# A GRU and transformer kernel: loops with fixed PSUM banks against one unrolled step list

**Profiler page.** One profiled execution on the slowest core, in us unless ns is written; L12 is line 12 of the kernel. 1 busy time (PEld: TensorE's weight loads), 2 busy tenths in 40 slices (PEclk: granted clock), 3 DMA queues, 4 the chain that ended last, 5 costly groups with the idle time before them and its releaser, 6 DMA issues.

```text
span 3413.8 us, 49807 instructions
## 1 busy us (share of the span) xinstructions
PE 3179.9 (93%) x16912; PEld 2613.6 (77%) x16912; DVE 1780.3 (52%) x3136; ACT 956.3 (28%) x1651; POOL 471.6 (14%) x537
## 2 busy tenths in 40 slices
PE   6999999996999989989999799999998999999799
PEld 5777877775888867878888587788876878888687
DVE  5666667665433455554343645434355463434743
ACT  3333333332232322232222222223222223223221
POOL 1332333220000030020001203000021030000302
PEclk9999999998999999999999999999999999999999
DMA  6111111114011122231111214112112151111212
GB/s 191 32 36 35 36 32 35 35 28 113 27 40 52 53 59 65 78 112 53 41 43 56 65 50 132 52 46 65 52 41 66 55 152 41 32 46 56 68 57 83
DMA packets 130951, 205.77 MB, mean 60 GB/s; under 512 B 24944, under 2 KB 41840, under 8 KB 130800
## 3 DMA queue, kind: packets, MB, share of 16 engines
q1 hardware_dynamic: 113568, 193.64, 18.7%
q10 hardware_dynamic: 17232, 10.14, 1.2%
HBM read 178.30 MB, written 25.43 MB: 60 GB/s over the span
## 4 chain that ended last, share of the span: by engine, by line
PE 34%; issue 27%; DVE 8%; POOL 5%; ACT 1%; DVEq 1%; DMA 0%; POOLq 0%; ACTq 0%; SPq 0%
PE ps_p L1226 16%; PE ps_o L1226 9%; PE ps_v L1226 5%; PE ps_pv L1293 2%; PE ps_s L1278 1%; POOL st L1004 1%; PE ps_pt L1285 1%; DVE v L1135 1%; POOL x L988 1%; DVE pr L1156 1%; POOL st L999 1%; DVE sc L1144 1%; DVE row_sum L1148 1%; ACT ex L1067 1%; POOL rstd L994 1%
## 5 line engine op out<-in xcount | busy, mean ns | idle before, releaser
L1226 PE MATMUL ps_p<-xnT_hi,wq_hi 128*128 128x512 f32 x1024 | 411.2, 402 | 17.6 <-DVE xnT_lo L1212 14.0
L1226 PE MATMUL ps_p<-xnT_lo,wq_hi 128*128 128x512 f32 x1024 | 403.6, 394 | 0.0
L1226 PE MATMUL ps_p<-xnT_hi,wq_lo 128*128 128x512 f32 x1024 | 403.6, 394 | 0.0
L1226 PEld LDWEIGHTS ps_p<-xnT_hi,wq_hi 128*128 128x128 f32 x1024 | 195.3, 191 | 61.4 <-issue 17.8
L1226 PE MATMUL ps_o<-wo_hi,at_hi 128*128 128x512 f32 x512 | 206.8, 404 | 22.9 <-DVE v L1135 18.7
L1226 PEld LDWEIGHTS ps_p<-xnT_hi,wq_lo 128*128 128x128 f32 x1024 | 195.2, 191 | 42.0
L1226 PEld LDWEIGHTS ps_p<-xnT_lo,wq_hi 128*128 128x128 f32 x1024 | 195.8, 191 | 38.8
L981 POOL TENSOR_TENSOR y<-y,gt 128x512 f32<-128x512 f32 x16 | 22.9, 1433 | 1405.5 <-DVE y L1169 1405.5
L1226 PE MATMUL ps_o<-wo_lo,at_hi 128*128 128x512 f32 x512 | 202.7, 396 | 0.0
L1063 ACT ACTIVATE v<-ps_p,f1b 128x512 f32<-128x512 f32 x128 | 88.0, 688 | 409.0 <-PE ps_p L1226 406.7
L1226 PE MATMUL ps_o<-wo_hi,at_lo 128*128 128x512 f32 x512 | 202.3, 395 | 0.0
(11 more groups left out here) (183 smaller groups left out, 7379.7 us busy)
## 6 DMA issues: line engine op xcount, KB each, us to landing
raw<-in_L_cond_qkv_w_dram SPq DMA_DIRECT2D x96, 512.0 KB, 3.7
raw<-in_L_cond_ffn_w_dram SPq DMA_DIRECT2D x64, 512.0 KB, 3.6
raw<-in_L_cond_out_w_dram SPq DMA_DIRECT2D x32, 512.0 KB, 3.7
x_res<-in_x_dram SPq DMA_DIRECT2D x128, 64.0 KB, 2.2
res_dram<-xh SPq DMA_DIRECT2D x128, 64.0 KB, 2.0
xr<-res_dram ACTq DMA_DIRECT2D x32, 256.0 KB, 3.8
gt<-gate_dram SPq DMA_DIRECT2D x64, 128.0 KB, 3.3
xr<-res_dram SPq DMA_DIRECT2D x32, 256.0 KB, 3.0
```

What stands on the lines that cost most here:

```text
L1226: last = nc.tensor.matmul(dst, a(ha, k), w(hw, k), start=(k == 0 and i == 0), stop=(k == KC - 1 and i == 2))
```

**Old kernel.**

| what | value |
|---|---|
| time, median of 3 | 3416.66 us (3413.46 to 3417.14) |
| span of the profiled execution | 3413.8 us |
| TensorE (PE) busy | 3179.9 us, 93% |
| VectorE (DVE) busy | 1780.3 us, 52% |
| ScalarE (ACT) busy | 956.3 us, 28% |
| GpSimd (POOL) busy | 471.6 us, 14% |
| weight loads of TensorE (PEld) | 2613.6 us, 77% |
| DMA, mean over the span | 60 GB/s |

**Task.**

```python
x = x + gru(cond, x)                                   # 64 sequential steps
ada = cond @ ada_w + ada_b                             # six parts
x1 = ln(x) * (1 + scale1) + shift1
q, k, v = split(x1 @ qkv_w + qkv_b)                    # 16 heads of 128
a = softmax(q @ k.T * 128**-0.5) @ v                   # over the 64 tokens of a sequence
x = x + gate1 * (a @ out_w + out_b)
x2 = ln(x) * (1 + scale2) + shift2
x = x + gate2 * (gelu(x2 @ ffn_w1 + ffn_b1) @ ffn_w2 + ffn_b2)
return x_before_the_block + x
```

**Patch.**

`recurrence` stays. `transformer` is rewritten. One list of steps for all four groups is made in Python and every engine is emitted from it without hardware loops. All products (`P` projections, `V` values, `O` attention outputs, `Fp` and `Fo` of the feed-forward) share three rotating banks. Softmax handles two tiles at once (512 columns): the 64 x 64 probability blocks of an even and an odd head are packed on the two halves of the partitions, so four transposes serve two tiles; the product with the values is then made of 64-row blocks, for each sequence in a bank of its own. Projections of the half that follows are done ahead between the steps of attention; in the last quad's third and fourth blocks there are none left, and the second LayerNorm's steps are there. `gate` for the last two tiles moves to VectorE. LayerNorm's `(x - mean) * rstd` moves from VectorE to ScalarE. GELU is applied twice by ScalarE (float32 and rounded) in place of once with a copy on VectorE. The second matrix product of the feed-forward for a half is interleaved with the first one of the next half. Weights come through three staging buffers in place of four, and the column-wise ones in halves of their columns.

```diff
-    RAW = 4
+    RAW = 3
+    BANKS = 3
+    LATE = TILES // 2
+    HURRY = TILES - 2
+    def ln_slots(g, which, tiles):
+        stages = [([[("gate", g, which, t)]] if which == 2 else []) +
+                  [[("norm", g, which, t)], [("scale", g, which, t)],
+                   [("lturn", g, which, t), ("shift", g, which, t)], [("halve", g, which, t)]] for t in tiles]
...
+    def mix(units, *sides):
+        sides = [list(s) for s in sides]
+        for n, u in enumerate(units):
+            yield u
+            for s in sides:
+                if s:
+                    yield from s.pop(0)
...
+    def attention(g):
...
+                ahead = [("P", g, s, 4 * (m % 2) + i) for i in range(4)] if s < 2 * QUADS else []
+                values = [("V", g, q, 2 * m), ("V", g, q, 2 * m + 1)]
+                outs = [("O", g, prev[0], 2 * prev[1] + i) for i in range(2)] if prev else []
+                if not ahead:
+                    yield from tail_block(g, m, values, outs)
+                    prev = (q, m)
+                    continue
+                if prev:
+                    yield from [("pv", g, *prev)]
+                yield from [("score", g, q, m)]
+                if prev:
+                    yield ("lower", g, *prev)
+                yield ("soft", g, q, m)
...
+                yield from mix(ahead[:3], side)
+                yield ("turn", g, q, m)
+                yield from mix(ahead[3:] + values + outs, late)
...
+    def tail_block(g, m, values, outs):
...
+        yield from [("pv", g, q, m - 1), ln("norm", a), ("score", g, q, m), ln("scale", a), ("lower", g, q, m - 1),
+                    ln("norm", b), ("soft", g, q, m), ln("scale", b), values[0], outs[0], ln("lturn", a), ln("shift", a),
+                    ("turn", g, q, m), ln("halve", a), outs[1], ln("gate", a + 2), ln("gate", b + 2), ln("lturn", b),
+                    ln("shift", b), values[1], ln("halve", b)]
...
-        ps_p = [ps("ps_p0"), ps("ps_p1")]
-        ps_v, ps_s, ps_pt, ps_pv, ps_o, ps_ln = (ps(f"ps_{n}") for n in ("v", "s", "pt", "pv", "o", "ln"))
+        ps_u = [ps(f"ps_u{i}") for i in range(BANKS)]
+        ps_s, ps_pt, ps_ln = ps("ps_s"), ps("ps_pt"), ps("ps_ln")
+        ps_pv = [ps(f"ps_pv{i}") for i in range(2)]
...
+        def bank(st):
+            return ps_u[place[st] % BANKS]
...
+                    nc.scalar.activation(v_sb[n % 2][:], bank(st)[:], ACT.Gelu, bias=bias)
+                    nc.scalar.activation(hid(r)[0][:, m, :], bank(st)[:], ACT.Gelu, bias=bias).then_inc(s_act_took, 1)
...
-                        for hd in range(HQ):
-                            done = nc.tensor.matmul(ps_pv[:, hd * P:(hd + 1) * P], v_sb[b][:, hd * P:(hd + 1) * P],
-                                                      pT[:, hd * P:(hd + 1) * P], start=True, stop=True)
...
+                    for x in range(4):
+                        last = nc.tensor.transpose(ps_pt[:, x * P:(x + 1) * P], soft[:, x * P:(x + 1) * P], ident[:])
...
+                    for i in range(2):
                         for hd in range(HQ):
+                            c, e = hd // 2, hd % 2
+                            x = (i * 2 + c) * P + e * T
+                            for s in range(2):
+                                keys = slice(s * T, (s + 1) * T)
+                                last = nc.tensor.matmul(ps_pv[s][:, (i * HQ + hd) * T:(i * HQ + hd + 1) * T],
+                                                        v_sb[i][keys, hd * P:(hd + 1) * P], pT[keys, x:x + T],
+                                                        start=True, stop=True)
```

More of the change, by code:

```diff
@@ new lines, in mix, with split @@
+    def mix(units, *sides):
[5 more added lines that the diff above has]
+                    yield from s.pop(0)
+        for s in sides:
+            for slot in s:
+                yield from slot
+    def split(g, name, *parts):
+        return [[("split", g, name, p)] for p in parts]
+    def attention(g):
+        prev = None
+        for q in range(QUADS):
+            last = q == QUADS - 1
+            for m in range(PAIRS):
+                s = 2 * q + m // 2 + 1
+                ahead = [("P", g, s, 4 * (m % 2) + i) for i in range(4)] if s < 2 * QUADS else []
[11 more added lines that the diff above has]
+                yield ("soft", g, q, m)
+                late = []
+                if m == 0:
+                    side = [[]] + split(g, ("V", q), 0, 1)
+                elif m == 1:
+                    side = split(g, ("O", q), 0, 1)
+                    if last:
+                        late = [[]] + split(g, ("F1", 0), 0, 1)
+                    else:
+                        late = split(g, ("Q", q + 1), 0) + split(g, ("K", q + 1), 0)
+                elif m == 2:
+                    side = [] if last else [[]] + split(g, ("Q", q + 1), 1) + split(g, ("K", q + 1), 1)
+                else:
+                    side = []
+                yield from mix(ahead[:3], side)
+                yield ("turn", g, q, m)
+                yield from mix(ahead[3:] + values + outs, late)
+                if m == PAIRS - 1 and not last:
+                    yield ("bv", g, q + 1)
+                prev = (q, m)
+        yield from [("pv", g, *prev), ("lower", g, *prev)]
@@ new lines, in ffn, with fp, fo @@
+    def ffn(g):
+        def fp(r):
+            return [("Fp", g, r, m) for m in range(HQ)]
+        def fo(r):
+            return [("Fo", g, r, i) for i in range(HQ)]
+        outs = [("O", g, QUADS - 1, TILES - 2 + i) for i in range(2)]
+        ln_a, ln_b = ln_slots(g, 2, [4, 5])[2:], ln_slots(g, 2, [6, 7])
+        yield ("norm", g, 2, 4)
+        first = fp(0)
+        yield from mix([first[0], *outs, *first[1:], *fo(0)], ln_a, [[]] * 2 + ln_b, [[]] + split(g, ("F2", 0), 0, 1))
+        yield from mix(fp(1), split(g, ("F1", 1), 0, 1))
+        last_group = g == GROUPS - 1
+        ln1_a = [] if last_group else ln_slots(g + 1, 1, [0, 1, 2, 3])
+        for r in range(1, 7):
+            f, hf = r // 2, r % 2
+            both = [u for pair in zip(fp(r + 1), fo(r)) for u in pair]
+            side = [[]]
+            if hf == 0 and f < 3:
+                side = [[], []] + split(g, ("F2", f + 1), 0, 1) + split(g, ("F1", f + 1), 0)
+            elif hf == 1 and 0 < f < 3:
+                side = [[]] + split(g, ("F1", f + 1), 1)
+            if r == 6 and not last_group:
+                side = [[]] * 5 + split(g + 1, ("Q", 0), 0)
+            extra = []
+            if r == 6:
+                extra = [x for slot in ln1_a[:4] for x in (slot, [])]
+            if r == 1:
+                side = [[]] * 2 + split(g, ("F2", 1), 0, 1) + side
+            yield from mix(both, extra, side)
+            if r == 3:
+                for t in range(FIN):
+                    yield ("finload", g, t)
+            if r == 6:
+                for t in range(FIN):
+                    yield ("fin", g, t)
+        if last_group:
+            for i in range(HQ):
+                yield ("Fo", g, 7, i)
+                yield ("fin", g, LATE + i)
+            return
+        side = split(g + 1, ("Q", 0), 1) + split(g + 1, ("K", 0), 0, 1)
+        yield from mix(fo(7), ln1_a[4:], side)
+        yield from first_projections(g + 1)
+        for i in range(HQ):
+            yield ("fin", g, LATE + i)
@@ new lines, in first_projections, with all_steps @@
+    def first_projections(g):
+        yield from mix([("P", g, 0, j) for j in range(8)], ln_slots(g, 1, [4, 5, 6, 7]))
+        yield ("bv", g, 0)
+    def all_steps():
+        side = split(0, ("Q", 0), 0, 1) + split(0, ("K", 0), 0, 1)
+        for n, slot in enumerate(ln_slots(0, 1, [0, 1, 2, 3])):
+            yield from slot
+            if n >= 3:
+                yield from side[n - 3]
+        yield from first_projections(0)
+        for g in range(GROUPS):
+            yield from attention(g)
+            yield from ffn(g)
@@ new lines, in transformer, with count_steps @@
+    steps = list(all_steps())
+    UNITS = ("P", "V", "O", "Fp", "Fo")
+    place = {}
+    taken = {"ACT": [], "DVE": []}
+    def count_steps():
+        seen = {}
+        by_act = by_dve = 0
+        for st in steps:
+            kind = "unit" if st[0] in UNITS else st[0]
+            place[st] = seen.get(kind, 0)
+            seen[kind] = place[st] + 1
+            if kind == "unit":
+                by_act += st[0] in ("P", "Fp")
+                by_dve += st[0] in ("V", "O", "Fo")
+                taken["ACT"].append(by_act)
+                taken["DVE"].append(by_dve)
@@ new lines, in transformer, with ln_n, ln2_n, done @@
+    count_steps()
+    unit_steps = [st for st in steps if st[0] in UNITS]
+    ln_steps = [st for st in steps if st[0] == "norm"]
+    ln2_place = {st: n for n, st in enumerate(st for st in ln_steps if st[2] == 2)}
+    fp_place = {st: n for n, st in enumerate(st for st in unit_steps if st[0] == "Fp")}
+    split_steps = [st for st in steps if st[0] == "split"]
+    def ln_n(st):
+        return place[("norm", *st[1:])]
```

(174 more changed lines are left out.)

846 lines of the change are left out of this document (316 added, 530 removed).

**Outcome.** New time over old: 0.9539, so faster.

| kernel | median | runs | ratio to before, 95% interval |
|---|---|---|---|
| before | 3415.4 us (3413.5 to 3417.1) | 4 | |
| changed | 3258.2 us (3255.0 to 3260.0) | 4 | 0.9539 (0.9526 to 0.9553) |

The change takes 157 us off. The profiled execution of the changed kernel has a span of 3256.3 us.

A forecast was written before the change was run, and what follows sets the result against it. TensorE was taken to bound the rewritten part. Savings of 120 us idle time, 65 us refills and low clock and 26 us transposes, less 25 us for smaller products, made 186 us: 3230 us, range 3140 to 3340 us.

The forecast's parts named there:

- the floor: TensorE from 660 us on: products 2089 us, attention 245 us and LayerNorm turns about 26 us must remain, 2360 us.
- the 394 us that were to lie above the floor: TensorE's 2754 us from 660 us on less 2360 us: 179 us idle, some 215 us low clock, drain and refill.
- Idle time, forecast at -120 us: TensorE from 660 us on: banks, step order, fewer softmax rounds and no loop edges remove about two thirds of 179 us.
- the 126 us of named waits: TensorE's waits: LayerNorm turns for VectorE 93.6 us, value products for their bank's copy-out 18.7 us, probabilities 13.8 us.
- Refills and clock, forecast at -65 us: TensorE from 660 us on: perhaps 65 us go of some 215 us of clocks below full, drain and refill around waits.
- The 26 us for half the transposes: Attention: packing the pair of tiles halves the transposes and saves 64 x 0.4 = 26 us.
- The 25 us set aside for the 16 smaller products: Probabilities times values: 16 products per pair, half the rows and columns, replace eight; 25 us allowed as a cost.
- No loop edges: Transformer's group and quad loops: their absence was one of several helps toward the 120 us of idle time, not priced alone.
- The strongest way to be slower: Last quad's blocks hold only four products, small products cost double (+114 us), waits just move: 3500 us; slower had chance 0.09.

**Why the prediction was right.**

**The outcome.** The kernel was forecast at 3230 us in a range of 3140 to 3340 us and took 3258 us, 157 us less than before; 186 were forecast. The main cause, as far as the runs show it, is the new list of steps: the order in which they stand in the engines' queues, together with the paired attention that this order carries. Writing out the loops, moving the scaling to ScalarE and releasing the LayerNorm bank early, all in the old order, gave 6 us; 151 us came only with the rest. And in the changed kernel one step put back by one product cost 64 us, all steps of a tile put together 191 us.

**The bound and the floor.** The prediction took TensorE as the bound, with 768 products of 2.72 us and 179 us of idle time. That held: after the change the products still stand 227 ns apart (the median) and idle time is 91 us. But the floor was set against the wrong stretch. The recurrence runs on TensorE until 783 us, not 660, and is busy for 117.5 us in between. Of the 394 us that were to lie above the floor, these 117.5 and 5.5 us of idle time belong to it. For low clock, drain and refill some 97 us were left, not 215.

**Idle time, forecast at -120 us, measured at -88.** This is the term that was oversized. Of the 126 us of named waits 43 were left. LayerNorm turns waiting for VectorE's two operations on the tile before went from 69.1 us to 3.5, probabilities from 13.8 to 0.3, and the waits for the value products' bank, 18.7 us, went altogether. But LayerNorm turns waiting for their own scaled tile rose from 24.5 to 39.2 us. What was left out is that the start of the transformer can't be spread, because no product is there to go between: the stretch from 660 to 1000 us lost 39.4 us before and 38.8 after. There the move to ScalarE even costs: the first tile stands ready for its scaling for 9.7 us, because ScalarE's program waits for all biases first. And 17.6 us of waits for the last normalized tile of a half stand at the start of the four groups, where nine such waits took 14.0 us before.

**Refills and clock, forecast at -65 us, and the terms around it.** Busy time fell by 70 us in all, where 65 + 26 - 25 = 66 were forecast, but not from the terms as priced, and that the sums agree is partly luck. The 65 us were meant as under a third of 215 us, and would be two thirds of the 97 that there were. The 26 us for half the transposes were right: twice as many cost 25 us. The 25 us set aside for the 16 smaller products with half the rows were too much. The blocks of a pair took 1.96 us before (two of 0.98) and 1.93 us now, where scores follow. Over the whole kernel these products, up to the next step, cost some 5 us more (118 against 124 us), and another 5 us more pass between a product and them.

**"No loop edges" was in the sum as a help, not as a cause.** With the loops alone written out the old kernel took 3391.5 us, 24 us less. That is real. With the scaling on ScalarE and the early release as well it took 3409.5 us, as the scaling in the old order costs 30 us. In the new order the same scaling is worth 23 us (put back on VectorE the changed kernel took 3281.6 us).

**The strongest way to be slower** was that in the last quad's blocks, which hold only four products beside the LayerNorm and softmax chains, waits just move, and that the small products take double their time (+114 us). Neither happened: the small products are priced above, and the two such blocks of the first group (1205 to 1240 us) hold 2.0 us of waits. But moving waits are what happens when the parts are taken singly. With the early release alone the LayerNorm waits fell from 69 to 36 us and the kernel took 3412.0 against 3415.2 us. With the scaling on ScalarE alone they fell to 40 us, and the kernel became 30 us slower (3445.6 against 3415.5 us), for ScalarE then stood at the scaling until VectorE's statistics and GpSimd's deviation were there, and the GELU that empties TensorE's bank stood behind it: 37 us of new waits. The change puts the scaling one product after the statistics. Taking just this distance away from the changed kernel gave 3322.4 us.

**Why the old order waited.** Here is VectorE in the kernel before, in the piece that ends the fifth longest, 4.40 us, of TensorE's 38 waits for the tile before (start us, us, operation, and in brackets the idle time before it and what ended it), and behind it what the transpose waited:

```profile
1922.67 0.69 DVE L1175 TENSOR_TENSOR y<-y,gt 128x512 f32<-128x512 f32 x1 [3.38 <-DMA gt<-gate_dram]
1923.28 0.69 DVE L1099 BATCH_NORM_STATS2 stat<-x 128x6 f32<-128x512 f32 x1
1924.07 0.18 DVE L1102 BATCH_NORM_AGGREGATE mv<-stat 128x2 f32<-128x6 f32 x1
1925.28 1.39 DVE L1110 TENSOR_SCALAR xn<-x,mv,rstd 128x512 f32<-128x512 f32 x1 [1.03 <-POOL rstd L994]
1926.59 1.48 DVE L1180 CAST wk_hi<-v 128x512 fp32r<-128x512 f32 x1
1928.11 0.69 DVE L1182 TENSOR_TENSOR wk_lo<-v,wk_hi 128x512 fp32r<-128x512 f32 x1
1928.72 0.68 DVE L1206 TENSOR_TENSOR tmp<-ps_ln,adaT 128x512 f32<-128x512 f32 x1
1929.60 0.69 DVE L1208 TENSOR_TENSOR tmp<-tmp,adaT 128x512 f32<-128x512 f32 x1 [0.20 <-DVE tmp L1206]
...
1930.35 1.12 PE L1324 MATMUL ps_ln<-ident,xn 128*128 128x128 f32 x4 [4.40 <-DVE tmp L1208]
```

The operation that TensorE waits for is 0.69 us long. It is late because VectorE before it stood 3.38 us for a gate's transfer and 1.03 us for GpSimd's deviation of another tile, and then did two operations that GpSimd slowed. VectorE is busy half of the span, so the piece speaks for the order and not the load. In the whole old transformer it stood 74.5 us at that scaling. In the changed kernel it is ScalarE that stands there, for 137.3 us, but at places where less of it reaches TensorE.

**What stays open.** Doubling the transposes prices half of them at 25 us, and two banks in place of three cost 15 us. The other 110 us or so of the 151 are order, pairing and the rest of the rewrite together. How much of attention's 70 us belongs to working on two tiles at once, and how much to three products between scores and transposes, wasn't run apart. Nor was the new order run with the old attention. Not tested either is VectorE's lighter load: of the 204 us that it lost, the scaling is some 61, which gained nothing in the old order; the other 140 or so (GELU's copy, softmax by pairs) were never put back. And as the parts don't add up, no exact share can be given: the loops (24 us), the scaling in its new place (23), the transposes (25) and the third bank (15) come to 87 of the 157 us when each is priced alone.

**What to carry to other kernels.**

Where every engine takes its steps in one fixed order, look in the timeline for the operation before the late one that stood waiting for a third engine, and give a producer and its consumer on another engine at least one long product of distance. A step moved to a less busy engine brings its wait along: put it where its input is long there, or it blocks the copy-outs behind it. Removing the wait that the profile names can give nothing while the next one on the same path stands right behind it, so judge an order by running the order.

**What the runs showed of the hardware.**

**VectorE slows beside GpSimd, in some operations.** The scaling of 128 x 512 on VectorE in the kernel before, 32 times on one tile and 32 times on another (ns: shortest, median, longest):

```profile
L1110 DVE TENSOR_SCALAR xn<-xr,mv,rstd x32: 541/546/1398, 793.8 to 2800.0; 128x512 f32<-128x512 f32 x32
L1110 DVE TENSOR_SCALAR xn<-x,mv,rstd x32: 1380/1401/1509, 1211.4 to 3241.0; 128x512 f32<-128x512 f32 x32
```

It is the same operation. The second kind comes with the second LayerNorm, where GpSimd begins a 1.28 us addition 0.17 us earlier (at 1925.11 us for the one at 1925.28 above) in all 32 cases. Three of the first kind are as slow, and these three too stand behind a GpSimd addition; the other 29 have none beside them. The Trainium skill, "SBUF — State Buffer", section "SBUF: two separate sides", says that VectorE and GpSimd share one pair of ports, which VectorE needs for operations in a two-port mode or with two inputs in SBUF, and that whichever starts first has it for the whole instruction, while the other blocks. The trace agrees: 546 ns alone, 1401 ns behind GpSimd. The LayerNorm addition with both inputs in SBUF (`tmp<-tmp,adaT`) took 0.69 us alone and 1.31 us beside GpSimd in the median, while the step before it (`tmp<-ps_ln,adaT`), which reads PSUM, took 0.68 us in both cases. On ScalarE the same work took 0.81 us beside a GpSimd addition.

**Small matmuls on half the rows overlap.** In the changed kernel, and behind it in the kernel before (start us, us, operation):

```profile
1602.90 2.00 PE L1296 MATMUL ps_pv<-pT,v 64*128 64x64 f32 x32
1604.84 1.15 PE L1273 MATMUL ps_s<-kT,qT 128*64 128x64 f32 x32
...
1830.07 1.05 PE L1293 MATMUL ps_pv<-pT,v 128*128 128x128 f32 x8
1831.05 0.69 PE L1278 MATMUL ps_s<-kT,qT 128*64 128x64 f32 x16
```

32 matmuls of 64 rows and 64 moving columns take 1.94 us to the start of the next block, 61 ns each, though each of them has a weight load of 128 columns. Before, eight with 128 rows took 0.98 us, 123 ns each. (The profile has two records for each of these float32 matmuls of the program.) The Trainium skill, "TensorEngine Tiling (Array Packing)", section "Key Properties", says that different tiles of the array can load weights and multiply in parallel. The starts fit that: in this block they come in pairs 6 or 7 ns apart, and most pairs in the kernel start 111 or 112 ns behind the one before, which is also the distance between two of the 128-row matmuls. Which half of the rows a record belongs to the profile doesn't show.
